# Low parts of the attention weights on GpSimd alone, maxima over two PSUM banks at once, one bank for the dense work

## What was changed

All low parts of the exponentials go to GpSimd. The scores for the maxima go to two tiles of two banks each in place of three of one bank, with one reduction over 1024 elements for each; the merge of the half maxima is gone, and the first scores of a head wait for both copies of the row of maxima. The dense work has one bank in place of two: a task begins once the one before it has been read, which for "o", "qk" and "v" is after its low half, since VectorE now takes that low half straight from PSUM and ScalarE no longer writes the f32 copy for them. VectorE also splits one slot earlier.

```diff
--- before.py
+++ after.py
@@ -72,12 +72,10 @@
 RING = 4
 R32 = 2
 LAG = 3
-DVE_PAIRS = (3, 7)
 SM_HALVES = 2 * GPB
 
 SM_AT = ((0, 1, 2), (3, 4, 5), (6, 7), (8, 9), (10, 11), (12, 13), (14, 15), ())
 ROW_AT = 7
-POOL_PAIRS = tuple(r for r in range(8) if r not in DVE_PAIRS)
 
 
 def prologue(nc, ctx, t, dram):
@@ -272,7 +270,6 @@
     k_st = [sb(f"k_st{e}", [P, L], F16) for e in range(NST)]
     p32 = [sb(f"p32_{i}", [P, 2, TILE], F32) for i in range(RING)]
     p_lo = [sb(f"p_lo{i}", [P, 2, TILE], F16) for i in range(RING)]
-    half_max = sb("half_max", [P, 2, GPB, 2], F32)
     row_max = sb("row_max", [P, 2, GPB], F32)
     neg_max = sb("neg_max", [P, 2, GPB], F16)
     raw = [sb(f"raw{i}", [P, TG, VW], F32) for i in range(2)]
@@ -284,14 +281,14 @@
     waited = sb("waited", [P, 1], F32)
     ln_ab = sb("ln_ab_att", [P, 2, KC], F32)
 
-    s_max = [ctx.enter_context(nc.psum_tensor(f"s_max{i}", [P, TILE], F32)) for i in range(3)]
+    s_max = [ctx.enter_context(nc.psum_tensor(f"s_max{i}", [P, NT, TILE], F32)) for i in range(2)]
     s_exp = [ctx.enter_context(nc.psum_tensor(f"s_exp{i}", [P, TILE], F32)) for i in range(2)]
     pv = ctx.enter_context(nc.psum_tensor("pv", [P, TG, P], F32))
-    bg = [ctx.enter_context(nc.psum_tensor(f"bg{i}", [P, TILE], F32)) for i in range(2)]
+    bg = ctx.enter_context(nc.psum_tensor("bg", [P, TILE], F32))
 
     def work(i):
 
-        return (*s_max, bg[1])[i][:]
+        return s_max[i // 2][:, i % 2, :]
 
 
 
...
...
@@ -519,15 +513,17 @@
             def dense_piece(b, h, r):
                 task, part, parts = dense[h, r]
                 kind, n = task[0], bg_at[task]
-                out = bg[n % 2]
+                out = bg
                 if part == 0:
-                    before = order[n - 2] if n >= 2 else None
+                    before = order[n - 1] if n >= 1 else None
                     if before and before[0] == "p":
                         pe.wait_ge(gated_done, b * 8 + before[1] + 1)
+                    elif before and before[0] == "x":
+                        pe.wait_ge(bg_hi, b * NSP + sp_at[before] + 3)
                     elif before:
-                        pe.wait_ge(bg_hi, b * NSP + sp_at[before] + 3)
+                        pe.wait_ge(bg_lo, b * NSP + sp_at[before] + 1 + R32)
                     else:
-                        pe.wait_ge(bg_hi, b * NSP + n + 1)
+                        pe.wait_ge(bg_lo, b * NSP + R32)
                 if kind == "o":
                     if task[2] == 0:
                         pe.wait_ge(o_ready, b * (2 * H) + 2 * H - 1 + task[1])
@@ -558,12 +554,13 @@
                 i, j = divmod(s, 2)
                 if s == 0:
                     pe.wait_ge(stack_in[h % NST], b * (16 * HEAD_DMAS * HEADS_OF_SLOT) + 16 * HEAD_DMAS * (h // NST + 1))
-                if s in (1, 2):
-                    pe.wait_ge(mrow_done, b * (2 * H) + 2 * h + s)
-                else:
-                    pe.wait_ge(sm_free, b * (SM_HALVES * H) + SM_HALVES * h + max(s - 2, 0) + 1)
-                nc.tensor.matmul(s_max[s % 3][:], q[0:STACK, i * P:(i + 1) * P], k[0:STACK, j * TILE:(j + 1) * TILE],
-                                 start=True, stop=True).then_inc(sm_full, 1)
+                    pe.wait_ge(mrow_done, b * (2 * H) + 2 * h + 2)
+                elif j == 0 and i >= 2:
+                    pe.wait_ge(sm_free, b * (GPB * H) + GPB * h + i - 1)
+                mm = nc.tensor.matmul(s_max[i % 2][:, j, :], q[0:STACK, i * P:(i + 1) * P], k[0:STACK, j * TILE:(j + 1) * TILE],
+                                      start=True, stop=True)
+                if j:
+                    mm.then_inc(sm_full, 1)
 
             def row_of_maxima(b, h):
                 e = h % 2
@@ -571,7 +568,7 @@
                 for u in range(NT):
                     for g in range(TG):
                         i = TG * u + g
-                        mm = nc.tensor.matmul(s_max[(SM_HALVES + u) % 3][STACK:STACK + 1, g * P:(g + 1) * P],
+                        mm = nc.tensor.matmul(s_max[0][STACK:STACK + 1, u, g * P:(g + 1) * P],
                                               neg_max[:, e, i:i + 1], t["ident16"][:], start=True, stop=True)
                     mm.then_inc(mrow_full, 1)
 
@@ -588,10 +585,7 @@
 
             def use_pair(b, h, r):
 
-                if r in DVE_PAIRS:
-                    pe.wait_ge(lo_dve, b * (NDV * H) + NDV * h + DVE_PAIRS.index(r) + 1)
-                else:
-                    pe.wait_ge(lo_pool, b * (NPL * H) + NPL * h + POOL_PAIRS.index(r) + 1)
+                pe.wait_ge(lo_pool, b * (8 * H) + 8 * h + r + 1)
                 if r % 4 == 0:
                     pe.wait_ge(raw_done, b * (2 * H) + 2 * h + r // 4 + 1)
                 if r == 0 and h == 12:
@@ -679,13 +673,17 @@
 
         @block.scalar
         def _(act):
-            def for_split(n, done, src, places, **func):
-
-                nc.scalar.activation(r32[n % R32][:], src, ACT.Identity, **func)
+            def high_of(done, places, **func):
+
                 for piece, place in places:
                     ins = nc.scalar.activation(place, piece, ACT.Identity, **func)
                 ins.then_inc(done, 1)
 
+            def for_split(n, done, src, places, **func):
+
+                nc.scalar.activation(r32[n % R32][:], src, ACT.Identity, **func)
+                high_of(done, places, **func)
+
             def norm_vectors(batch):
 
                 for k, ab in enumerate((t["ln_a"], t["ln_b"])):
@@ -705,17 +703,18 @@
                 act.wait_ge(bg_full, b * NBG + n + 1)
 
                 act.wait_ge(bg_lo, b * NSP + s + 1)
-                src = bg[n % 2][:]
-                if kind in ("o", "x"):
-                    if kind == "x" and task[1:] == (0, 0):
+                src = bg[:]
+                if kind == "x":
+                    if task[1:] == (0, 0):
                         act.wait_ge(ab_ready, b * 2 + 4)
-                    for_split(s, bg_hi, src, [(src, h_hi[task[1]][:, task[2], :])],
-                              **(norm_args(task[2]) if kind == "x" else {}))
+                    for_split(s, bg_hi, src, [(src, h_hi[task[1]][:, task[2], :])], **norm_args(task[2]))
+                elif kind == "o":
+                    high_of(bg_hi, [(src, h_hi[task[1]][:, task[2], :])])
                 elif kind == "qk":
                     c, u = task[1:]
-                    for_split(s, bg_hi, src, [(src, qk_hi[:, c, u * TILE:(u + 1) * TILE])], **qk_args(c))
+                    high_of(bg_hi, [(src, qk_hi[:, c, u * TILE:(u + 1) * TILE])], **qk_args(c))
                 else:
-                    for_split(s, bg_hi, src, v_hi(src, *task[1:]))
+                    high_of(bg_hi, v_hi(src, *task[1:]))
 
             def empty_pv(b, h, half):
                 act.wait_ge(pv_done, b * (8 * H) + 8 * h + 4 * (half + 1) + RING)
@@ -727,7 +726,7 @@
                 for u in range(NT):
                     act.wait_ge(mrow_full, b * (2 * H) + 2 * h + u + 1)
                     nc.scalar.copy(q_st[h % NST][STACK:STACK + 1, u * TILE:(u + 1) * TILE],
-                                   s_max[(SM_HALVES + u) % 3][STACK:STACK + 1, :]).then_inc(mrow_done, 1)
+                                   s_max[0][STACK:STACK + 1, u, :]).then_inc(mrow_done, 1)
 
             def window(b, last):
                 if not last:
@@ -805,7 +804,7 @@
 
             def window(b, last):
                 for h in range(H):
-                    for r in POOL_PAIRS:
+                    for r in range(8):
                         if (h, r) in bias_at:
                             add_bias(b, bias_at[h, r])
                         if h in (2, 3) and r == 1 and not last:
@@ -875,7 +874,17 @@
             def split_bg(b, task):
 
                 dve.wait_ge(bg_hi, b * NSP + sp_at[task] + 3)
-                low_of(sp_at[task], bg_lo, {"o": norm_low, "x": norm_low, "qk": qk_low, "v": v_low}[task[0]](*task[1:]))
+                src = bg[:]
+                if task[0] == "x":
+                    low_of(sp_at[task], bg_lo, norm_low(*task[1:]))
+                elif task[0] == "qk":
+                    (x, hi, lo), = qk_low(*task[1:])(src)
+                    nc.vector.scalar_tensor_tensor(out=lo, in0=x, scalar=t["cols"][:, C_QK + task[1]:C_QK + task[1] + 1],
+                                                   in1=hi, op0=ALU.add, op1=ALU.subtract).then_inc(bg_lo, 1)
+                else:
+                    for x, hi, lo in {"o": norm_low, "v": v_low}[task[0]](*task[1:])(src):
+                        ins = nc.vector.tensor_tensor(lo, x, hi, ALU.subtract)
+                    ins.then_inc(bg_lo, 1)
 
             def residual(b, n, product, full, value, free, free_value):
 
@@ -886,22 +895,16 @@
                 nc.vector.tensor_tensor(xr[n % 4][:], gated[n % 2][:], xr[n % 4][:], ALU.add).then_inc(x1_ready, 1)
 
             def take_max(b, h, s):
-                e = h % 2
-                dve.wait_ge(sm_full, b * (SM_HALVES * H) + SM_HALVES * h + s + 1)
```

(44 more changed lines are left out.)

## The computation

```python
h = layernorm(x, g1, be1) * (1.0 + scale_msa) + shift_msa
qkv = (h @ Wqkv + bqkv).reshape(B, L, 3, H, HD)      # H = 16 heads of HD = 32
attn = jnp.einsum('blhd,bmhd->bhlm', q, k) * HD ** (-0.5)
attn = jax.nn.softmax(attn, axis=-1)
out = jnp.einsum('bhlm,bmhd->blhd', attn, v).reshape(B, L, D)
x = x + gate_msa * (out @ Wproj + bproj)
```

## The kernel as it stood

| | us |
|---|---|
| time, median of 3 | 3010.1 |
| span of the profiled execution | 3009.1 |
| TensorE busy | 2700.5 (90%) |
| VectorE busy | 2071.3 (69%) |
| ScalarE busy | 1142.4 (38%) |
| GpSimd busy | 1071.1 (36%) |
| first and last neg_max (L897, one for each head, 64 in all) | 202.5 and 1539.8 |
| neg_max of successive heads, start of a batch, in slices of 4 us from | 200, 224, 248, 272, 296, 316 |
| the same, heads 5 and on, in slices from | 340, 360, 380, 400, 420, 440, 460, 480, 500, 520, 540 |
| the same, last batch, from head 5 on, in slices from | 1340, 1356, 1376, 1392, 1412, 1428, 1448, 1464, 1484, 1500, 1520, 1536 |

### One profiled run, no edit

One profiled execution on the slowest core, in us unless ns is written; L12 is line 12 of the kernel. 1 busy time (PEld: TensorE's weight loads), 2 busy tenths in 40 slices (PEclk: granted clock), 3 DMA queues, 4 the chain that ended last, 5 costly groups with the idle time before them and its releaser, 6 DMA issues. The chain is left out here.

```text
span 3009.1 us, 53747 instructions
## 1 busy us (share of the span) xinstructions
PE 2700.5 (90%) x19682; PEld 1429.5 (48%) x19896; DVE 2071.3 (69%) x3366; ACT 1142.4 (38%) x2047; POOL 1071.1 (36%) x600
## 2 busy tenths in 40 slices
PE   8678889779988889887776999999999999999997
PEld 5344555445554455544443444444444444444443
DVE  2459999899989999999976746533655445534554
ACT  1344756556655666645543312111122112111211
POOL 0126566556656566666651012100310012100310
PEclk7789999889999899998778999999999999999999
DMA  6022000210012000120005310010001000110001
GB/s 254 2 70 72 18 22 22 83 50 18 22 49 79 28 23 19 49 80 22 23 12 180 113 47 1 36 36 1 8 8 64 1 1 8 36 36 1 8 8 63
DMA packets 48838, 125.56 MB, mean 42 GB/s; under 512 B 9224, under 2 KB 9352, under 8 KB 43164
## 3 DMA queue, kind: packets, MB, share of 16 engines
q1 hardware_dynamic: 48576, 122.02, 12.5%
HBM read 75.70 MB, written 21.05 MB: 32 GB/s over the span
## 5 line engine op out<-in xcount | busy, mean ns | idle before, releaser
L815 POOL TENSOR_TENSOR p_lo<-p 128x1024 f16<-128x1024 f32 x384 | 781.9, 2045 | 603.0 <-ACT p L741 600.8
L741 ACT ACTIVATE p<-s_exp 128x512 f32<-128x512 f32 x1024 | 559.7, 604 | 398.7 <-PE s_exp L585 396.4
L891 DVE TENSOR_REDUCE half_max<-s_max 128x1 f32<-128x512 f32 x1024 | 655.4, 682 | 79.6 <-PE s_max L565 71.2
L1223 ACT ACTIVATE fr<-hid,cols 128x512 f32<-128x512 f32 x256 | 175.9, 687 | 967.2 <-PE hid L1173 965.3
L565 PE MATMUL s_max<-k_st,q_st 96*128 96x512 f16 x1024 | 421.0, 415 | 117.2 <-DVE half_max L891 96.6
L1306 DVE CAST a_hi<-fr 128x512 f16<-128x512 f32 x256 | 123.7, 483 | 565.3 <-ACT fr L1223 560.2
L1274 POOL TENSOR_TENSOR frstd<-fvar_eps,minus_half 128x4 f32<-128x4 f32 x25 | 25.5, 1022 | 1080.3 <-DVE fvar_eps L1336 1080.3
L1173 PE MATMUL hid<-fh_hi,wf_hi 128*128 128x512 f16 x1024 | 388.8, 380 | 6.7 <-DVE fh_lo L1308 6.7
L1173 PE MATMUL hid<-fh_hi,wf_lo 128*128 128x512 f16 x1024 | 388.6, 379 | 4.0 <-issue 0.2
L1188 PE MATMUL acc<-wf_hi,a_lo 128*128 128x512 f16 x1024 | 388.1, 379 | 3.0
L1188 PE MATMUL acc<-wf_hi,a_hi 128*128 128x512 f16 x1024 | 388.1, 379 | 0.0
(11 more groups left out here) (156 smaller groups left out, 3569.1 us busy)
## 6 DMA issues: line engine op xcount, KB each, us to landing
stage<-in_ada SPq DMA_DIRECT2D x12, 1024.0 KB, 8.5
xr<-in_x SPq DMA_DIRECT2D x40, 256.0 KB, 3.6
x_dram<-xr SPq DMA_DIRECT2D x40, 256.0 KB, 2.4
fx<-x_dram SPq DMA_DIRECT2D x10, 1024.0 KB, 4.8
fgates<-in_w SPq DMA_DIRECT2D x10, 1024.0 KB, 4.8
xt<-in_x SPq DMA_DIRECT2D x8, 1024.0 KB, 10.4
q_st<-qk_hi SPq DMA_DIRECT2D x128, 64.0 KB, 2.0
k_st<-qk_hi SPq DMA_DIRECT2D x128, 64.0 KB, 2.0
```

Of the source, the lines that this page charges most:

```text
L741: nc.scalar.activation(p32[r % RING][:, i % 2, :], s_exp[i % 2][:], ACT.Exp, scale=SCALE).then_inc(exp_done, 1)
L815: nc.gpsimd.tensor_tensor(p_lo[r % RING][:].rearrange("p c n -> p (c n)"), flat, flat.bitcast(BF16)[:, 1::2], ALU.subtract).then_inc(lo_po ...
L891: nc.vector.reduce_max(half_max[:, e, s // 2, s % 2:s % 2 + 1], s_max[s % 3][:], AX_X).then_inc(sm_free, 1)
L1223: nc.scalar.activation(r32[n % 4][:], src, func, bias=bias, scale=scale).then_inc(r32_full, 1)
```

## Expected

The prediction took VectorE and TensorE to bound the heads by turns. Gains of 30, 26 and 16 us, together 72, against losses of 54 us in heads 0 and 4, gave 2990 us, range 2930 to 3050.

## Timing with the edit

The kernel now needs 5.4% more time.

The kernel takes 3173.3 us (median of 4 runs, 3164.93 to 3188.27) against 3010.0 us for the one before on the same chip: ratio 1.0544, 95% interval 1.0525 to 1.0563, so 163 us slower. The profiled execution has a span of 3163.1 us against 3009.1.

The account below looks back on a forecast made before the run.

Parts of the forecast that it names:

- the bank's cost was charged to heads 0 and 4 alone: Heads 0 and 4, dense task in every slot: slots run in series, 6 us lost four times and 10 three times, 54 us.
- the 4 forecast: Heads 0 and 4: transposes, scores, exponentials, emptying and low part in series, some 4 us a slot against 2.5 to 3.
- gains of 56 us: Heads 1 to 3 gain 30 us over twelve heads; 33 dense heads of 20 us gain 0.8 each, 26 us.
- its rival's case: Single bank's chain at 5 us a slot, TensorE at half clock, GpSimd holding lean heads: 3050 us; chance of slower 0.32.
- VectorE's relief: Attention heads: one maximum for two, two low parts and the merge of halves gone, about 5.5 us a head off VectorE.
- 16.6 were forecast: Twelve lean heads of the last batch go from 17.9 to 16.6 us, a gain of 16 us.
- the floor: Lean heads of the last batch: GpSimd's eight low parts of 2037 ns, 16.3 us a head, set the limit.
- booked as a gain: Two maxima of 682 ns become one of 1.2 us; waiting for both rows, up to 0.6 us a head, counted inside gains.
- The strongest way to the other side: Single bank's chain reaches 5 us a slot, TensorE at half clock, GpSimd holds lean heads: 3050 us; chance of slower 0.32.

## Looking back

### Why the prediction was wrong

The forecast was 2990 us with a range of 2930 to 3050; the kernel takes 3173.3 us, where 3010 were taken before.

**The main cause is the single PSUM bank for the dense work.** With the dense part of the change alone, on the kernel before, the time was 3262.8 us; with the second bank given back to that kernel and nothing else, it was 3022.7 us. So one bank costs 240 us there. In the whole change TensorE waits 151.8 us at the first matmul of dense tasks, before about 3 us. The whole change with a second bank was not run, so the bank's share of its 163 us is not measured by itself; but with the bank free after ScalarE's reads alone it still took 3162.4 us.

**The step that failed: the bank's cost was charged to heads 0 and 4 alone.** The prediction took it that only there a task follows a task in the next slot, and put 54 us on them. For these heads the mechanism was right: one bank in place of two cost them 66 us with the dense part alone, and a slot took 4.3 us in the timeline against the 4 forecast. In the whole change they lost 33 us (18.4 and 14.3), partly because the "2.5 to 3 us" a slot of before was too low: head 0 took 3.7 us a slot in the mean of the four batches. For all others it took the one bank to be free in time and booked gains of 56 us. They lost 98 us, 37.1 in heads 1 to 3 and 60.9 in heads 5 to 15. With the dense part alone, the one bank cost 76 us in heads 1 to 3 and 93 us in the five heads 6, 7, 11, 14 and 15, and only 5 us in the other dense heads. Two things were overlooked. A task that ends in slot 7 of a head is followed by one in slot 0 of the next, with no slot between; the heads just named are those. And the bank is freed at the end of a chain through two in-order queues: ScalarE's exponentials stand before its high half, and VectorE's maxima, and in the dense part alone its attention low part, stand before the low half. One such low part of 2.51 us stood in a wait of TensorE of 3.88 us.

**TensorE has an in-order queue too, and the clock followed.** While it waits for the bank it does not issue the scores behind it, so ScalarE starves as well: it waited 672.1 us for s_exp after the change and 396.4 before. In the attention stage the mean granted clock was 0.90 before, 0.88 with the whole change, and 0.82 with the dense part alone, where TensorE's busy time for the same matmuls grew by 103 us beside 155 us of new idle time. The clock is granted at two levels, 1.2 and 2.4 GHz, and the lower one was in force more where TensorE waited more: over the first head 0 it was busy 17.24 of 23.0 us at a mean clock of 0.80 before, and 18.74 of 28.7 us at 0.69 after. The prediction had the lower clock only in its rival's case.

**VectorE's relief was put too high, and little of it could be spent.** The prediction took 5.5 us a head off VectorE: shorter maxima, two low parts and a merge. The maximum over 1024 took 1221 ns, as estimated (1.2 us), and the low parts and the merge did go (238 and 57 us of busy time). But over the attention stage VectorE's busy time fell only from 1252.4 to 1123.0 us, 2.0 us a head, since its small operations grew: o_sum from 38 to 153 us in all, o_rows from 40 to 88, neg_max from 26 to 76. And two low parts less on VectorE gained only where the bank made them stand in its chain: 144 us beside one bank. On the kernel before, the same move alone cost 45 us (3053.8 us). The prediction booked a gain from it in all heads but 0 and 4.

**Why GpSimd's extra work slows VectorE was not in the sum.** With all low parts on GpSimd and nothing else changed, o_sum went from 262 to 994 ns and o_rows from 292 to 889, and TensorE's wait for neg_max from 62.9 to 103.9 us. In the last batch's heads after the change, the start and duration of what VectorE does behind neg_max:

```profile
1568.95 1.97 DVE L914 TENSOR_TENSOR o_sum<-raw 128x128 f32<-128x128 f32 x1
...
1571.03 1.80 DVE L920 TENSOR_TENSOR o_rows<-o_sum,inv_l 128x128 f32<-128x128 f32 x1
...
1572.83 1.89 DVE L914 TENSOR_TENSOR o_sum<-raw 128x128 f32<-128x128 f32 x1
1574.82 1.79 DVE L920 TENSOR_TENSOR o_rows<-o_sum,inv_l 128x128 f32<-128x128 f32 x1
1576.54 1.21 DVE L902 TENSOR_REDUCE row_max<-s_max 128x1 f32<-128x1024 f32 x1
```

and of the matmul that needed its maxima:

```profile
1577.81 0.61 PE L560 MATMUL s_max<-k_st,q_st 96*128 96x512 f16 x1 [4.84 <-DVE row_max L902]
```

Four small operations of 1.8 to 2.0 us each, about the length of one GpSimd low part, run in a row while GpSimd is busy without a pause. The first maximum of the head begins only at 1576.54, and with two tiles TensorE stands for 4.84 us. The Trainium skill ("SBUF — State Buffer", section "SBUF: two separate sides") says that VectorE and GpSimd share a port pair under a lock held for the whole instruction, which a VectorE operation with two inputs in SBUF needs while GpSimd reads. By that rule the small operations take a GpSimd operation's length and the maxima, read from PSUM, are untouched: this trace agrees, with 1926 ns for o_sum in those heads and 1221 ns for the maximum. The neg_max operation has one input, which the case of two inputs does not cover, and grew as well, from 172 to 1081 ns in those heads.

**The heads without dense work rose from 18.1 to 20.0 us, where 16.6 were forecast.** GpSimd's 16.3 us a head did not become the floor; it was busy 14.57 of 20 us there. The new maxima, with two tiles in place of three and both copies of the row awaited before the first score, had been booked as a gain and are a cost. With two low parts a head back on VectorE and the rest of the change kept, the kernel took 3317.7 us, against 3262.8 with the dense part alone: 55 us, of which 26 in these heads, which took 20.5 us and not 18.1. So they lose without any extra work on GpSimd. With the low parts moved alone they took 18.8. Tiles and row were not told apart. That the burst of small operations explains the loss in these heads was tried by moving the normalisations into the next head's slots 2 and 5: the heads stayed at 20.0 us, and the kernel took 3300.3 us, so as an explanation by itself it fell.

**The strongest way to the other side** in the prediction had the right mechanism and too small a price: it put 5 us on a slot of the single bank's chain, with the lower clock beside it and GpSimd as the limit of the heads without dense work, for 3050 us. What it lacked was the bank's cost at the borders of the other heads; the floor by GpSimd that it added did not come.

The parts depend on each other. In this order they give about the whole: dense part +254 us, new maxima on top of it +55, low parts on top of both -144. But the low parts first, by themselves, are +45.

### What to carry to other kernels

Count how often a buffer is reused back to back in every stretch, across the borders of the loops as well, and walk the whole chain that frees it through each in-order queue, with what stands before it there, before giving up the second buffer. Here a PSUM bank taken from a ring whose tasks run through three engines cost 240 us, and the wider reduction that it paid for gained nothing: it made the kernel 55 us slower. Moving the low parts cost 45 us alone and gained 144 beside the single bank, so a part of a change is worth measuring both alone and beside the others. Work moved to GpSimd is not free for VectorE: where GpSimd had no pause, VectorE's additions and multiplications of 128 elements in SBUF each grew to about the length of a GpSimd operation.

### What the runs showed of the hardware

- A VectorE addition of 128 elements on a partition took 262 ns in the mean before, when GpSimd's work had pauses, and 1926 ns while GpSimd ran 1.9 us operations back to back; maxima read from PSUM kept their time (682 ns over 512 and 1221 ns over 1024 across two banks).
- VectorE's operation for the low half of a query or key, 512 elements on a partition, took 750 to 752 ns with one input in PSUM, bias included; with both inputs in SBUF it had taken 675 to 2405 ns, 1331 in the mean.
- The same matmuls took 103 us more of TensorE's busy time where one bank was taken away, at a mean granted clock of 0.82 in place of 0.90.
